# Top-64 attention: unread dense products on TensorE between the halves of a step

## The chip, the cores and the metric

One core of one Trainium2 chip runs the whole program. The metric is device microseconds of one execution, the median of several. TensorE has two clock levels, 1.2 and 2.4 GHz; the profile gives the granted one as a share, 0.50 or 1.00.

## What is computed

The reference is a decoder of four layers and twelve sub-layers, four batch elements of 512 tokens and 128 features, each sub-layer followed by a layer norm of the sum. The change touches the tenth, L3_attn: causal attention of 16 heads of 8 features, in which queries, keys and values keep only their largest feature and each query keeps its 64 best keys.

```python
feature_keep = min(HEAD_DIM, max(1, math.ceil(HEAD_DIM * (k_keep / Tx))))   # 1 of 8
q = _sparsify_last_dim_topk(proj(wq), feature_keep)      # k and v alike
scores = jnp.einsum('bhqd,bhkd->bhqk', q, k) / math.sqrt(HEAD_DIM)
scores = jnp.where(causal[None, None], neg_inf, scores)
topk_vals, topk_idx = jax.lax.top_k(scores, k_keep)      # 64 of up to 512
attn = jax.nn.softmax(_scatter_last(jnp.full_like(scores, neg_inf), topk_idx, topk_vals), axis=-1)
return jnp.einsum('btc,dc->btd', out, wo)                # out: attn @ v, heads joined
```

## The kernel before

program() runs mamba, a cross attention over the four batch elements, and a mixture of experts; then a hardware loop over the four batch elements b runs stages 3 to 11, among them sparse_attention (line 1627). Each pass of that loop executes the same instructions.

sparse_attention does not sort. A key beats another for a query if its order is higher; the kernel counts, by products of 0/1 and sign matrices, how many keys beat each key, and keeps a key if that count is under 64. Each engine has its own list of instructions, written out by hand in the order of execution, and the lists meet in semaphores.

The heads are taken in NG = 4 steps m of G = 4 heads, a step in two pairs p = 2m (the even half) and p = 2m + 1 (the odd half), a pair in TB = 4 blocks jt of 128 keys. TensorE's calls are:

- front(m, part), line 1774: transposes of tokens to features for step m (L1768), their turn against each other (L1795), and q_rows (L1751, L1752). Part 2 for m = 0 waits for DVE's sums (semaphore wsum).
- contest(m, x, j), line 1831: which keys win against which, four products of 32 rows in two banks pairs (L1851). ACT evicts one pair (L2037), DVE the other (L2210) into the tile won. For m = 0 two sets of banks alternate; for later steps there is one, so each call waits for the evictions of the call before (wa, wd).
- before(m), line 1854: wins in earlier blocks, 24 products of 32 columns (L1863), after all evictions of contest. ACT (L2043) and DVE (L2230) evict.
- seen(m, i), line 1809: head i's wins as queries see them, eight products of 8 rows (L1827). DVE evicts (L2201) with semaphore ed; the third and fourth call reuse the banks of the first and second and wait for their evictions.
- score(p, jt), line 1867: scores in banks 6 and 7 (L1880, L1883). ACT takes the exponential (L2055, semaphore ex), for which the next score call waits.
- value(p, jt), line 1887: the counts, in banks 4 and 5 (L1900, L1905, L1910). DVE compares them with 64 and masks the exponentials (select, L2218, semaphore se), for which the next value call waits.
- weigh(m), line 1915: the masked exponentials times values, and their sums (L1925).
- project(m): the output projection (L1933).

The order on TensorE (lines 1937 to 1970) is: front(0, 0) and (0, 1), contest for step 0, before(0), seen(0, 0) to seen(0, 3), then score(0, 0), front(0, 2), score(0, 1) to score(0, 3). Then for each m the even half (value(2m, jt), score(2m + 1, jt), front(m + 1, jt)), the four seen calls of step m + 1, the odd half (value(2m + 1, jt), contest of step m + 1, score(2m + 2, jt), contest), before(m + 1) and weigh(m). In step 3 nothing follows, so its halves are value and score with project, and value alone. DVE's list has, in the same order, select, the evictions of seen, select, two evictions of contest a round, before and divide.

Of the kernel before, what the change touches and what calls it, by code (L numbers as in the profile page):

```python
# [12 lines left out]
P = 128  # L13
B = 4
S = 512
TB = S // P
# [1610 lines left out]
def sparse_attention(nc, env, w, b):  # L1627
# [5 lines left out]
    X, XT, ps = w.X, w.XT, w.ps  # L1633
# [12 lines left out]
    with ExitStack() as ctx:  # L1646
# [18 lines left out]
        won = sb("won", [P, 3, 2, 2, TB, S], F16)  # L1665
        with ExitStack() as early:
# [3 lines left out]
            m = sb("feature_max", [P, 2, G3])  # L1670
# [27 lines left out]
        with nc.Block() as block:  # L1698
            @block.tensor
            def _(t):  # L1700
# [73 lines left out]
                def front(m, part):  # L1774

                    if part == 0:
                        if m == 0:
                            t.wait_ge(s["ca"], TB * H // 2)
                            t.wait_ge(s["cd"], TB * H // 2)
                        else:  # L1780
                            t.wait_ge(s["ctd"], 2 * m)
                        if m >= 2:
                            t.wait_ge(s["no"], m - 1)
                        if m == 1:
                            t.wait_ge(s["qse"], 1)
                            t.wait_ge(s["ed"], G)
                        t.wait_ge(s["kn"], 1)
                        turn_group(ps[0], lambda at: flat(kts)[:, at:at + P], G * m, "k1p")
                        turn_group(ps[3], lambda at: qws_flat[:, at:at + P], G * m, "qwp")
                    if part == 1:  # L1790
                        if m == 1:
                            t.wait_ge(s["kse"], 1)
                        t.wait_ge(s["k1e"], m + 1)
                        for x in range(2):
                            t.matmul(ps[1 + x][:, :], to_against(x), k1[:, :], start=True, stop=True).then_inc(s["k2p"], 1)  # L1795
                        turn_group(ps[0], lambda at: qws_flat[:, at + HD:at + HD + P], G * m, "qmp")
                    if part == 2:
                        if m == 0:
                            t.wait_ge(s["ed"], G)
                        t.wait_ge(s["wsum"], 1)  # L1800
                        t.wait_ge(s["qwe"], m + 1)
                        turn_group(ps[3], lambda at: flat(qss)[:, at:at + P], G * m, "qsp")
                        t.wait_ge(s["k2e"], 2 * m + 2)
                        turn_group(ps[1], lambda at: flat(kss)[:, at:at + P], G * m, "ksp")
                        t.wait_ge(s["qme"], m + 1)
                        if m >= 1:
                            q_rows(m, ps[0])

                def seen(m, i):

                    n = G * m + i
                    if m == 0:
                        t.wait_ge(s["ctd"], 2)
                        t.wait_ge(s["wd"], 2 * TB)
                    elif i % 2 == 0:
                        t.wait_ge(s["qfe"], m + 1)
                        t.wait_ge(s["kse"], m + 1)
                    else:
                        t.wait_ge(s["k2e"], 2 * m + 2)
                        t.wait_ge(s["qse"], m + 1)  # L1820
                    if i >= 2:
                        t.wait_ge(s["ed"], n - 1)
                    r = slice(R * i, R * i + HD)
                    for x in range(2):
                        for c in range(TB):
                            at = slice(c * P, (c + 1) * P)
                            ins = t.matmul(ps[2 * (i % 2) + x][:, at], k2[r, 0, at], qw[r, m % 2, x, at], start=(c == 0),  # L1827
                                           stop=(c == TB - 1), skip_group_check=True)
                    ins.then_inc(s["ep"], 1)
# [107 lines left out]
                for part in range(2):  # L1937
                    front(0, part)
# [3 lines left out]
                for i in range(G):  # L1942
                    seen(0, i)
# [4 lines left out]
                for m in range(NG):  # L1948
                    more = m + 1 < NG
                    for jt in range(TB):  # L1950
                        value(2 * m, jt)
                        score(2 * m + 1, jt)
                        if more and jt < 3:
                            front(m + 1, jt)
                        if more and jt == 3:
                            for i in range(G):
                                seen(m + 1, i)
                        if not more and jt < 3:
                            project(jt)
                    for jt in range(TB):  # L1960
                        value(2 * m + 1, jt)
                        if more:
                            contest(m + 1, jt // 2, 2 * (jt % 2))
                            score(2 * m + 2, jt)
                            contest(m + 1, jt // 2, 2 * (jt % 2) + 1)
                    if more:
                        before(m + 1)
                    weigh(m)
                project(NG - 1)
# [551 lines left out]
```

## Time and profile before

| | |
|---|---|
| median of 3 runs | 4177.58 us (4174.19 to 4179.61) |
| profiled execution | 4180.83 us, its span 4179.0 us |
| granted TensorE clock, mean over the span | 0.776 |
| TensorE busy | 3276.7 us of the span, 16980 products |
| DVE, ACT, POOL busy | 2530.1, 1505.4, 993.2 us |

A matmul's duration in a row reaches to its end in the pipeline; how far apart two of them start says what one costs in a sequence. Times of a row count from the first instruction of the span. "[1.17 <-DVE ...]" behind a row is the engine's idle time ahead of it and what ended it. "x8" is the number of instructions merged into the row. A row of windows has the stretch (start:end), its length, then the busy time and number of instructions of TensorE's matmuls, its weight loads, DVE, ACT and POOL, then the granted clock as a share, the DMA engines' busy share and GB/s.

### The profile page before, as it was taken

To read this page: it belongs to the slowest core of one execution; us is meant where nothing else is said; L and a number is where in the kernel's file an instruction comes from. 1 tells how busy PE (TensorE), PEld (TensorE's weight loads), DVE (VectorE), ACT (ScalarE), POOL (GpSimd) and SP (SyncE) were. 2 spreads that over 40 slices of the span, in tenths; PEclk is the share of its full clock that TensorE was granted. 3 is DMA by queue.
4 is the path that set the end of the run, shared out by engine and by line. 5 is a ranking of instruction groups with operands and counts; after the bars stand their busy time and mean duration, and the time that the engine had idled before them with its cause. 6 is when DMAs were issued, how large, how long until landed. Compare 5 with 4: busy or idle time off the path is not lost. (4 is left out here: it accounts for less than half of the span.)

```text
span 4179.0 us, 46028 instructions
## 1 busy us (share of the span) xinstructions
PE 3276.7 (78%) x16980; PEld 1611.3 (39%) x16980; DVE 2530.1 (61%) x3767; ACT 1505.4 (36%) x2293; POOL 993.2 (24%) x585
## 2 busy tenths in 40 slices
PE   5888888888767799478698678798678787687887
PEld 1222222222245567245245345245345245244344
DVE  1888888889866533644654644654644664645554
ACT  3444444454323333222443222443223442213442
POOL 1666666666610000020300110300110300210200
PEclk8788888889766799687677787677787677787676
DMA  1000000000000000200000200000200000200000
GB/s 48 1 1 12 1 1 11 1 1 1 1 3 3 13 23 17 108 1 1 0 1 1 85 1 1 1 1 1 85 1 1 1 1 1 85 1 1 1 1 11
DMA packets 21826, 54.77 MB, mean 13 GB/s; under 512 B 7358, under 2 KB 12961, under 8 KB 19566
## 3 DMA queue, kind: packets, MB, share of 16 engines
q1 hardware_dynamic: 21614, 51.97, 3.4%
q8 instruction: 130, 2.13, 0.2%
q14 instruction: 82, 0.67, 0.1%
HBM read 50.91 MB, written 1.05 MB: 12 GB/s over the span
## 5 line engine op out<-in xcount | busy, mean ns | idle before, releaser
L238 POOL TENSOR_TENSOR mamba_states<-mamba_states,mamba_c_of_state 128x1024 f32<-128x1024 f32 x256 | 601.9, 2355 | 396.3 <-DVE mamba_states L203 396.3
L203 DVE TENSOR_TENSOR_SCAN mamba_states<-mamba_da,bank 128x1024 f32<-128x1024 f32 x256 | 584.9, 2285 | 7.9
L285 ACT ACTIVATE mamba_da<-bank 128x1022 f32<-128x1022 f32 x256 | 261.6, 1022 | 574.1 <-PE bank L392 455.3
L380 PE MATMUL bank<-mamba_dtu,mamba_selectors 32*128 32x512 f32 x1024 | 378.2, 742 | 56.2 <-DVE mamba_states L203 56.2
L165 DVE TENSOR_TENSOR bank<-bank,mamba_b_of_state 128x1024 f32<-128x1024 f32 x256 | 311.7, 1217 | 155.0 <-PE bank L380 154.1
L392 PE MATMUL bank<-mamba_dt,mamba_a_of_state 32*128 32x512 f32 x1024 | 381.4, 737 | 4.0 <-ACT mamba_da L285 4.0
L2218 DVE SCALAR_TENSOR_TENSOR sa_exp<-bank,sa_exp 128x1024 f32<-128x1024 f32 (+3 forms) x128 | 105.2, 822 | 159.1 <-PE bank L1910 159.1
L801 POOL MEMSET x3context_t_three_times<- 128x9 f32 x4 | 0.4, 106 | 830.6 <-POOLq L2270 830.6
L380 PEld LDWEIGHTS bank<-mamba_dtu,mamba_selectors 32*128 32x128 f32 x1024 | 102.5, 208 | 215.8 <-DVE mamba_states L203 118.4
L2210 DVE TENSOR_SCALAR sa_won<-bank 128x1024 f16<-128x1024 f32 x128 | 153.9, 1220 | 50.7 <-PE bank L1851 50.7
L1553 DVE TENSOR_TENSOR lt_decayed<-bank,lt_decay 128x1024 f32<-128x1024 f32 (+3 forms) x128 | 104.9, 824 | 114.3 <-PE bank L1487 114.3
L407 PE MATMUL bank<-mamba_states,mamba_selectors 128*32 128x512 f32 x1024 | 172.0, 753 | 1.3 <-POOL mamba_states L238 1.3
L2037 ACT ACTIVATE sa_won<-bank 128x1024 f16<-128x1024 f32 x128 | 128.3, 1027 | 98.2 <-PE bank L1851 97.5
L2055 ACT ACTIVATE sa_exp<-bank 128x1024 f32<-128x1024 f32 (+3 forms) x128 | 90.1, 704 | 185.7 <-PE bank L1883 143.4
L1289 POOL TENSOR_TENSOR la_products<-la_products 128x512 f32<-128x512 f32 x64 | 81.3, 1270 | 261.7 <-DVE la_products L1326 261.7
L1079 DVE SCALAR_TENSOR_TENSOR moe_acc<-bank,combine_w_pair,moe_acc 128x128 f32<-128x128 f32 x128 | 44.9, 351 | 162.6 <-PE bank L1043 152.6
L1883 PE MATMUL bank<-sa_q_rows,sa_k_rows 32*128 32x256 f32 (+3 forms) x512 | 142.5, 643 | 0.0
L429 PE MATMUL bank<-mamba_xn_t,mamba_w_conv 128*128 128x512 f32 x256 | 130.3, 634 | 14.6 <-ACT mamba_before_silu L315 12.8
L1282 POOL MEMSET la_k_padded<- 128x32 f32 x4 | 0.5, 126 | 565.8 <-POOLq L628 565.8
L1030 PE MATMUL bank<-moe_x_t,moe_w 128*128 128x512 f32 x256 | 121.9, 624 | 16.2 <-PEq L1083 11.3
L1062 ACT ACTIVATE moe_h_t<-bank,moe_b 128x512 f32<-128x512 f32 x128 | 88.0, 687 | 114.1 <-PE bank L1030 113.6
L1043 PEld LDWEIGHTS bank<-moe_w,moe_h_t 128*128 128x128 f32 x1024 | 118.7, 192 | 13.4 <-issue 13.2
(478 smaller groups left out, 6756.1 us busy)
## 6 DMA issues: line engine op xcount, KB each, us to landing
lt_decay<-in_lt_decay SPq DMA_DIRECT2D x4, 4096.0 KB, 16.5
gm_w<-in_gm_w SPq DMA_DIRECT2D x8, 1024.0 KB, 5.8
moe_w<-in_moe_w SPq DMA_DIRECT2D x18, 256.0 KB, 2.7
lt_wq<-in_lt_wq SPq DMA_DIRECT2D x4, 1024.0 KB, 18.6
mamba_w_x_and_taps<-in_mamba_taps SPq DMA_DIRECT2D x4, 640.0 KB, 3.8
lt_rope<-in_lt_rope SPq DMA_DIRECT2D x4, 512.0 KB, 17.5
lt_wo<-in_lt_wo SPq DMA_DIRECT2D x4, 512.0 KB, 20.3
mamba_w<-in_mamba_w SPq DMA_DIRECT2D x4, 404.0 KB, 4.3
```

The costliest lines, as they stand in the source:

```text
L165: v.tensor_tensor(psU(g), psU(g), Bn[:, task % 2, None, :].broadcast_to([P, 2, S]), ALU.mult)\
L203: v.tensor_tensor_scan(hs[:, g % RH, :, :].rearrange("p f s -> p (f s)"), dA[:, g % RD, :, :].rearrange("p f s -> p (f s)"), psU(g).rearra ...
L238: p.tensor_tensor(h, h, Cn[:, task % 2, None, :].broadcast_to([P, 2, S]), ALU.mult).then_inc(s["m_hc"], 1)
L285: a.activation(dA[:, i % RD, :, 1:S], psA[:, :, 1:S], ACT.Exp).then_inc(s["m_da"], 1)
L380: ins = t.matmul(psU(i)[:, j, :], sU[rows, q, :], dtu[rows, k % 2, f, :], start=True, stop=True)
L392: ins = t.matmul(psA[:, j, :], sA[rows, k // B % 2, f, q, :], dt[rows, k % 2, f, :], start=True, stop=True)
L407: ins = t.matmul(psY[32 * c:32 * c + 32, :], sG[:, q, :], hs[:, (2 * i + c // 2) % RH, c % 2, :], start=False, stop=(q == 3), skip_group_c ...
L429: ins = t.matmul(psP[:, :], wc[:, l % 2, x, f * P:(f + 1) * P], xn[:, x:x + S], start=(x == 0), stop=(x == K - 1))
L1030: t.matmul(ps[k % 4][:, :], w1[:, x, n, :], XT[:, TB * b:TB * b + TB, :].rearrange("p c n -> p (c n)"), start=True, stop=True).then_inc(s[ ...
L1883: ins = t.matmul(ps[6 + hh][:, 0:width[jt]], kf[r, m, jt * P:(jt + 1) * P], qf[r, m % 2, jt * P:S], start=False, stop=True, skip_group_che ...
L2037: a.activation(won[:, 2 * m % 3, :, x, j, :], bank2(base), ACT.Sign).then_inc(s["wa"], 1)
L2210: v.tensor_scalar(won[:, (2 * m + 1) % 3, :, x, j, :], bank2(base + 2), -1.0, 1.0, ALU.max, ALU.min)\
```

## The change

A function keep_busy(p, times) issues products that nobody reads: stationary the first 128 columns and moving the 512 columns of two parts of the tile won (128 rows, f16), into bank 4, which value overwrites later. For p of 1 and up it first waits until DVE has masked every block of the pairs below p, since bank 4 is read there. It is called with 12 in front(0, 2), ahead of the wait for the evictions of seen and for the sums; with 3 ahead of the third and fourth seen call of each step; with 4 ahead of before(m + 1). In the odd half of steps 0 to 2 one such product stands ahead of value in the second, third and fourth round, behind a wait for the mask of the round before.

```diff
--- before.py
+++ after.py
@@ -1796,6 +1796,7 @@
                         turn_group(ps[0], lambda at: qws_flat[:, at + HD:at + HD + P], G * m, "qmp")
                     if part == 2:
                         if m == 0:
+                            keep_busy(0, 12)
                             t.wait_ge(s["ed"], G)
                         t.wait_ge(s["wsum"], 1)
                         t.wait_ge(s["qwe"], m + 1)
@@ -1806,9 +1807,19 @@
                         if m >= 1:
                             q_rows(m, ps[0])
 
+                def keep_busy(p, times):
+
+
+                    if p >= 1:
+                        t.wait_ge(s["se"], TB * p)
+                    for _ in range(times):
+                        t.matmul(ps[4][:, :], won[:, p % 3, 0, 0, 0, 0:P], won[:, p % 3, 1, 0, 0, :], start=True, stop=True)
+
                 def seen(m, i):
 
                     n = G * m + i
+                    if i >= 2:
+                        keep_busy(max(2 * m - 1, 0), 3)
                     if m == 0:
                         t.wait_ge(s["ctd"], 2)
                         t.wait_ge(s["wd"], 2 * TB)
@@ -1958,12 +1969,17 @@
                         if not more and jt < 3:
                             project(jt)
                     for jt in range(TB):
+                        if more and jt:
+                            t.wait_ge(s["se"], TB * (2 * m + 1) + jt)
+                            t.matmul(ps[4][:, :], won[:, (2 * m + 1) % 3, 0, 0, 0, 0:P], won[:, (2 * m + 1) % 3, 1, 0, 0, :],
+                                     start=True, stop=True)
                         value(2 * m + 1, jt)
                         if more:
                             contest(m + 1, jt // 2, 2 * (jt % 2))
                             score(2 * m + 2, jt)
                             contest(m + 1, jt // 2, 2 * (jt % 2) + 1)
                     if more:
+                        keep_busy(2 * m + 2, 4)
                         before(m + 1)
                     weigh(m)
                 project(NG - 1)
```

## Rows read from the trace of the kernel before

**Rows 1.** The page: granted clock in 40 slices of the span (tenths).

```profile
PEclk8788888889766799687677787677787677787676
```

**Rows 2.** Windows: attention of the first batch; from there to the next.

```profile
2057.00:2251.00 194.00, 162.74 (x1461) 86.47 (x1459) 99.42 (x107) 74.80 (x102) 0.00 (x0) 0.74 0.00 1
...
2251.00:2674.80 423.80, 323.60 (x1278) 171.92 (x1279) 232.92 (x479) 127.77 (x233) 73.13 (x66) 0.74 0.05 21
```

**Rows 3.** Windows: even halves of steps 0 and 1, first batch.

```profile
2089.38:2107.75 18.37, 18.37 (x105) 10.20 (x102) 4.26 (x5) 5.34 (x9) 0.00 (x0) 0.51 0.00 1
2138.76:2149.02 10.26, 10.16 (x108) 5.96 (x104) 4.76 (x6) 6.11 (x10) 0.00 (x0) 1.00 0.01 2
```

**Rows 4.** Windows: scores before step 0; seen and odd half; step 2.

```profile
2076.80:2089.30 12.50, 8.68 (x40) 4.09 (x42) 5.92 (x8) 2.92 (x4) 0.00 (x0) 0.50 0.00 0
...
2149.00:2151.80 2.80, 1.69 (x31) 1.29 (x30) 1.74 (x3) 0.98 (x2) 0.00 (x0) 1.00 0.00 0
2152.00:2162.00 10.00, 9.87 (x78) 6.27 (x76) 7.10 (x7) 2.96 (x3) 0.00 (x0) 0.50 0.01 2
...
2196.30:2216.60 20.30, 18.06 (x126) 8.51 (x130) 13.58 (x15) 11.28 (x13) 0.00 (x0) 0.50 0.00 1
```

**Rows 5.** Timeline of TensorE: start us, us; L1795 at full and at half clock.

```profile
2058.38 0.61 PE L1795 MATMUL bank<-sa_k_order,sa_half 128*128 128x512 f16 x2 [0.56 <-DVE sa_k_order L2188]
...
2099.21 1.03 PE L1795 MATMUL bank<-sa_k_order,sa_half 128*128 128x512 f16 x2
```

**Rows 6.** Source view of L1795: duration of one, shortest, median and longest (ns).

```profile
L1795 PE MATMUL bank<-sa_k_order,sa_half x32: 379/390/634, 2058.4 to 4039.2; 128*128 128x512 f16 x32
```

**Rows 7.** Timeline of TensorE: seen of step 0, then the scores and front.

```profile
2075.77 0.60 PE L1827 MATMUL bank<-sa_q_sign,sa_k_against 8*128 8x128 f16 x8 [1.17 <-DVE sa_seen L2201]
2076.90 1.01 PE L1827 MATMUL bank<-sa_q_sign,sa_k_against 8*128 8x128 f16 x8 [0.53 <-DVE sa_seen L2201]
...
2078.16 2.08 PE L1883 MATMUL bank<-sa_q_rows,sa_k_rows 32*128 32x512 f32 x4
2082.26 0.58 PE L1768 MATMUL bank<-sa_half,sa_q_side_tokens 128*128 128x128 f16 x4 [2.02 <-issue]
...
2083.66 1.65 PE L1883 MATMUL bank<-sa_q_rows,sa_k_rows 32*128 32x384 f32 x4
2086.22 0.39 PE L1880 MATMUL bank<-sa_counting 128*128 128x128 bf16 x2 [0.91 <-ACT sa_exp L2055]
2086.54 1.22 PE L1883 MATMUL bank<-sa_q_rows,sa_k_rows 32*128 32x256 f32 x4
...
2088.79 0.80 PE L1883 MATMUL bank<-sa_q_rows,sa_k_rows 32*128 32x128 f32 x4
```

**Rows 8.** Windows: value(2m, 3) to before, steps 0 to 2; before and weigh.

```profile
2107.75:2131.39 23.64, 19.63 (x169) 10.77 (x169) 17.77 (x17) 11.66 (x14) 0.00 (x0) 0.71 0.00 1
2149.02:2172.94 23.92, 20.09 (x170) 11.11 (x170) 17.77 (x17) 11.66 (x14) 0.00 (x0) 0.70 0.01 1
2190.27:2213.60 23.33, 19.33 (x169) 10.63 (x169) 17.68 (x17) 11.66 (x14) 0.00 (x0) 0.63 0.00 1
2131.39:2138.76 7.37, 7.37 (x88) 3.06 (x90) 1.38 (x2) 0.60 (x1) 0.00 (x0) 0.77 0.01 2
```

**Rows 9.** Timeline of DVE: turn and rounds of step 1 (L2218 is select).

```profile
2150.49 4.77 DVE L2201 SCALAR_TENSOR_TENSOR sa_seen<-bank,sa_half 128x1024 f16<-128x1024 f32 x4 [0.39 <-PE bank L1827]
2156.60 1.23 DVE L2218 SCALAR_TENSOR_TENSOR sa_exp<-bank,sa_exp 128x1024 f32<-128x1024 f32 x1 [1.34 <-PE bank L1910]
...
2161.68 0.96 DVE L2218 SCALAR_TENSOR_TENSOR sa_exp<-bank,sa_exp 128x768 f32<-128x768 f32 x1 [0.51 <-PE bank L1910]
...
2165.40 0.68 DVE L2218 SCALAR_TENSOR_TENSOR sa_exp<-bank,sa_exp 128x512 f32<-128x512 f32 x1
...
2168.84 0.41 DVE L2218 SCALAR_TENSOR_TENSOR sa_exp<-bank,sa_exp 128x256 f32<-128x256 f32 x1
```

**Rows 10.** Timeline of TensorE: before(1), at the end of step 0.

```profile
2131.39 2.75 PE L1863 MATMUL bank<-sa_won,sa_k_one_hot 128*32 128x512 f16 x24 [1.42 <-DVE sa_won L2210]
```

## What I expect and why: the prediction

> **What bounds the kernel now.** I read the page first: TensorE is the busiest engine, 3276.7 us of the span, and its granted clock stands at seven to eight tenths over most of the span [rows 1]. The change touches one of twelve stages, the top-64 attention of each batch, so I took that stage next: 194.00 us, clock 0.74, 162.74 us of TensorE work in the first batch [rows 2]. The other three show the same to 0.05 us. So one batch can be worked out and multiplied by four. DVE is busy for 99.40 us of it and ACT for 74.80, so TensorE sets the pace over most of the stage, and what it executes costs twice as much at 1.2 GHz as at 2.4.
>
> Then the same work at both levels. The even half of step m, from value(2m, 0) to value(2m, 3), has the same instructions in steps 0, 1 and 2. It takes 18.37 us in step 0 at clock 0.51 and 10.26 us at 1.00 in step 1 [rows 3]; step 2 has the row of step 1. TensorE was busy for all 18.37 us of the slow one, so idle time is not what kept the clock down there: at the lower level this mixture of 32-row and small products goes on at the lower level, at the upper level it goes on at the upper. What differs is what came before. Ahead of steps 1 and 2 stands weigh, a dense stretch; ahead of step 0 stand four score calls with pauses, 8.68 us busy of 12.50, at 0.50 [rows 4]. That is the first place where the change puts products.
>
> The second place is the turn from the even to the odd half, where seen waits for DVE: 1.69 us busy of 2.80 in step 1 at full clock, and 10 us at half follow [rows 4]; step 0 shows the same pair. So the clock falls after each sparse patch and is back only some 10 us later. Step 2 falls a little later and stays down for 20.30 us [rows 4].
>
> **The change part by part**, per batch. It removes and moves nothing, no DMA and no instruction of DVE or ACT. It adds 57 products, 128 rows by 128 columns by 512: 12 before front(0, 2), 3 before each of the last two seen calls of four steps (24), one in each of three rounds of three odd halves (9), 4 before before(m + 1) three times (12). The price of one comes from L1795, the same shape: two together took 0.61 us at full clock and 1.03 at half [rows 5]; one lasts 0.38 to 0.39 us at full and up to 0.63 at half [rows 6], so they stand 0.22 and 0.41 us apart (0.62 taken for the latter).
>
> Waits added: each product of an odd round waits for the select that the value call behind it awaits anyway; the ones before before(m + 1) wait for a select that DVE ends ahead of its last two evictions of contest, for which before waits; the ones in seen wait for a select that stands ahead of DVE's seen evictions, and the next seen call waits for those. So no wait ends later through them, and what is queued behind them on TensorE is delayed by the products themselves alone.
>
> 1. Products in seen. The two gaps in step 0 are 1.17 and 0.53 us [rows 7]. Three products fill 0.66 us at full clock and 1.23 at half: cost 0 to 0.13 us at full, 0.06 + 0.70 = 0.8 at half. If that cover were gone the six would cost 1.3 to 2.5. In step 0 they end in front of a longer wait, so I take 0.
>
> 2. The 12 products. score(0, 0) ends at 2078.16 + 2.08 = 2080.24, front(0, 2) starts at 2082.26 after 2.02 us of waiting for DVE's sums [rows 7]. Twelve take 12 x 0.41 = 4.9 us at half, 2.7 at full; front starts 0.7 to 2.9 us later. If the clock rises during them, the 7.12 us from front to value(0, 0) at 2089.38 shrink: the score calls of 1.65, 1.22 and 0.80 us [rows 7] come near to half, as does front, some 2.5 us together, while ACT's exponentials between them keep their length. Ends: -0.5 and +2.9. I take 0, the delay and the gain cancelling.
>
> 3. The even half of step 0: 18.37 to 10.26, so -8.1 us, if the clock is full at value(0, 0) and holds; 0 if it has fallen. The weak spot is the stretch in between: after the last product come some 4.6 us of short score calls that wait for ACT (the 0.91 us in [rows 7]), and after patches as sparse as that the trace shows falls [rows 4]. Against it stand the full even halves of steps 1 and 2, in all four batches. The clock's changes are not tied to instructions, so the four batches can come out differently. Between the ends I take two thirds, -5.5 us, nearer to steps 1 and 2 because the products are as dense as the weigh before them.
>
> 4. From value(2m, 3) to before(m + 1): 23.64, 23.92 and 23.33 us at clock 0.71, 0.70, 0.63 [rows 8]. With the clock held: 1.47 us from value at 2149.02 to the first eviction of seen at 2150.49, 4.6 for the four evictions (4.77 in the row), then rounds by DVE, each from one select to the next: 3.72 and 3.44 us for the second and third at full clock (2161.68, 2165.40, 2168.84), the first 5.08 at half (2156.60 to 2161.68) [rows 9], about 4.1 at full as the second plus 0.26 for the longer select and 0.1 for the longer value; the last about 3.2, the third less 0.27 of select. Add 0.2 for the odd products (0.22 each, partly beside DVE's 1.2 us evictions) and 0.7 for the tail, where sparse work can still find the clock low. Sum 21.4. Steps 1 and 2 start at full clock already, so I take all of 2.5 and 1.9 us; in step 0 it depends on part 3, so two thirds of 2.2, 1.5. The next limit is DVE, which works 17.77 us of this stretch [rows 8]. If the clock stays at half, the products cost here: 0.8 in seen and 3 x 0.41 in the rounds, +2.0 a step.
>
> 5. before and weigh, 7.37 us in step 0 [rows 8] and up to 0.3 less in steps 1 and 2. before runs 24 products in 2.75 us behind a gap of 1.42 at half clock [rows 10]. At full it would take about half, -1.3 a step, -3.9 in all. Four products take 0.9 us (in the gap) or 1.64 (+0.2, in all +0.7). I take -1.0: the last round before it is the sparsest, so the clock will often have fallen there.
>
> Sum: 0 + 0 - 5.5 - (1.5 + 2.5 + 1.9) - 1.0 = -12.4 us a batch, -49.6 in four. The profiled execution took 4180.8 us (span 4179.0); the median of the runs is 4177.6, 3.2 lower, and I take the same difference from it: **4128 us**. Best ends of all parts: -0.5 - 8.1 - 2.2 - 2.5 - 1.9 - 3.9 = -19.1, times four -76, 4101.
>
> One thing is outside the sum: the other stages of a batch run at 0.74 clock over 423.80 us [rows 2] and meet the clock's changes at other moments. If 1% of that time, 4.2 us, changes level, it is worth up to half of that, 2.1 us, in either direction: 8 us in four batches, added to both ends.
>
> A rule against the change. In the slow even half TensorE was busy 18.37 of 18.37 us and the clock stayed at 0.51 [rows 3]. The Trainium skill, page "TensorE: Matmul & The Clock Gate", section "Why this matters for your kernels", says the opposite: continuously busy TensorE gets the full clock, and it is long idle gaps between bursts that lose it. By that rule no gap of this stage (2.02 us the longest in step 0) is what lowers the clock, and filler would only add its own time. The trace does not agree in that stretch; the time by the rule is the second rival below.
>
> **The rivals.** First, the products do not carry the clock over the score calls: part 3 and the step 0 share of part 4 are nil in every batch. Then 2.5 + 1.9 + 1.0 = 5.4 us a batch remain, 21.6 in four: 4156. For it: falls after sparse patches [rows 4]. Against: twelve products are the densest thing in that region.
>
> Second, the other side: the clock does not follow the products, and each is paid at half. 2.9 in part 2, 0.8 in each of four steps of seen (3.2), 9 x 0.41 = 3.7 in the rounds, 0.7 in part 5: 10.5 us a batch, 42 in four, 4220. It decides where the gains of parts 3 to 5 are under that cost. For it: 18.37 busy microseconds that raised nothing. Against: weigh, the dense stretch, precedes every full even half.
>
> Third, all holds in every batch: parts 3 and 4 in full, part 5 as taken: 8.1 + 6.6 + 1.0 = 15.7, 63 in four, 4115. Fourth, gains and costs cancel, or another stage gives back what this one gains: 4178.
>
> **How the numbers follow.** Forecast 0.40 (its own range 4105 to 4150), third 0.22, first 0.18, fourth 0.09, second 0.11. The range takes the best end, 4101, less 8, and the first rival with 8 and a little of its cost above it: 4093 to 4168; it leaves out the second rival and most of the fourth, 0.2. Faster by over 0.2% (8 us, about what a measurement of this kernel can tell): 0.40 + 0.22 + 0.18 = 0.80. Within it 0.09, slower 0.11.
>
> **What would show it.** Right: the even half of step 0 near 10.3 us at clock 1.00 in most batches; value(0, 0) still near 2089.4; no idle before the last seen calls beyond DVE's own; first rounds of the odd halves near 4.1 us; the stage's clock well over 0.74 and its length near 182 us. Wrong: an even half of 18 us at 0.5 with front(0, 2) near 2085, odd rounds that last longer by 0.4 us each, or batches whose other stages have become longer.

## The result, and the profile after

The median of four runs is 4139.31 us (4135.71 to 4141.08), against 4175.89 us for four runs of the kernel before beside them (4173.48 to 4179.61): a ratio of 0.9911, 95% interval 0.9893 to 0.9928. The prediction was 4128, with 4093 to 4168 as its range; its distance from 4177.58, the time before that it started from, was 49.6 us, and the medians show 36.6. The profiled execution of after took 4137.87 us, 43.0 less than that of before. The change is faster, by nine tenths of a per cent.

The page of after: the span, the busy times, and the granted clock in 40 slices, which answers to [rows 1].

```profile
span 4136.1 us, 46484 instructions
...
PE 3269.8 (79%) x17208; PEld 1581.1 (38%) x17208; DVE 2531.0 (61%) x3767; ACT 1504.8 (36%) x2293; POOL 992.3 (24%) x585
...
PEclk8788888889767699778688788697787697787796
```

The products are added work, and yet TensorE is busy for 6.9 us less (3276.7 before). The mean granted clock rose from 0.776 to 0.801.

Windows of after in the first batch. The columns are the stretch and its length, busy time and instructions of PE, PEld, DVE, ACT and POOL, granted clock, DMA share and GB/s. In this order: the even half of step 0 (answers to [rows 3]), the three stretches from value(2m, 3) to before(m + 1), the three of before and weigh (both to [rows 8]), the whole attention from its first projection to its last division, and the other stages from there to the next batch's attention.

```profile
2089.83:2099.90 10.07, 10.07 (x106) 5.93 (x100) 4.26 (x5) 5.26 (x9) 0.00 (x0) 1.00 0.01 2
2099.90:2121.81 21.91, 20.23 (x183) 9.56 (x182) 17.73 (x17) 11.65 (x14) 0.00 (x0) 0.92 0.00 1
2139.40:2161.20 21.80, 19.78 (x184) 9.47 (x183) 17.74 (x17) 11.62 (x14) 0.00 (x0) 0.96 0.01 2
2177.88:2199.85 21.97, 20.17 (x183) 9.47 (x182) 17.73 (x17) 11.65 (x14) 0.00 (x0) 0.93 0.00 1
2121.81:2129.14 7.33, 7.33 (x90) 2.73 (x90) 1.38 (x2) 0.60 (x1) 0.00 (x0) 0.77 0.01 2
2161.20:2167.61 6.41, 6.41 (x89) 2.56 (x89) 1.38 (x2) 0.60 (x1) 0.00 (x0) 0.89 0.01 3
2199.85:2207.41 7.56, 7.56 (x89) 2.79 (x90) 1.38 (x2) 0.60 (x1) 0.00 (x0) 0.75 0.01 2
...
1996.55:2234.81 238.26, 203.03 (x1647) 92.07 (x1647) 142.94 (x178) 104.10 (x154) 38.92 (x29) 0.82 0.00 1
2234.81:2604.12 369.31, 281.97 (x1148) 159.56 (x1149) 189.57 (x408) 98.42 (x183) 34.10 (x38) 0.76 0.06 25
```

The same two long windows of before, which did not stand ahead of the prediction:

```profile
1995.98:2248.18 252.20, 207.24 (x1590) 100.54 (x1590) 143.01 (x178) 104.17 (x154) 38.96 (x29) 0.70 0.00 1
2248.18:2613.79 365.61, 279.12 (x1148) 157.89 (x1149) 189.33 (x408) 98.39 (x183) 34.17 (x38) 0.77 0.06 25
```

So the account of one batch is a gain of 13.94 us in the attention and a loss of 3.70 in stages whose instructions are the same, 1148 matmuls in both. The gain is the same in all four batches, and the loss in the first three, to 0.05 us. Four times the gain, less three times 3.70 for the stages between, 1.1 us for those after the last batch and 0.6 for a later start of the first batch, make the 43.0. (The first batch starts between 1991.55 and 2003.64 us in the traces of this case, though no kernel has an edit ahead of it.)

| us, first batch | before | after | difference | predicted |
|---|---|---|---|---|
| attention's start to value(0, 0) | 93.40 | 93.28 | -0.12 | 0 |
| even half of step 0 | 18.37 | 10.07 | -8.30 | -5.5 |
| value(2m, 3) to before, m = 0 | 23.64 | 21.91 | -1.73 | -1.5 |
| the same, m = 1 | 23.92 | 21.80 | -2.12 | -2.5 |
| the same, m = 2 | 23.33 | 21.97 | -1.36 | -1.9 |
| before and weigh, three steps | 21.67 | 21.30 | -0.37 | -1.0 |
| attention | 252.20 | 238.26 | -13.94 | -12.4 |
| other stages of the batch | 365.61 | 369.31 | +3.70 | 0, 2 either way |

How the first of these came about stands in TensorE's timeline of after, seen and scores of step 0 (start, duration, line, operation, tiles, shapes, count, and in brackets the idle time before it and its releaser); L1816 is the added product, and the rows answer to [rows 7].

```profile
2075.08 0.82 PE L1816 MATMUL bank<-sa_won 128*128 128x512 f16 x3
2076.31 0.60 PE L1838 MATMUL bank<-sa_q_sign,sa_k_against 8*128 8x128 f16 x8 [0.41 <-DVE sa_seen L2217]
2076.85 1.03 PE L1816 MATMUL bank<-sa_won 128*128 128x512 f16 x3
...
2079.10 2.08 PE L1894 MATMUL bank<-sa_q_rows,sa_k_rows 32*128 32x512 f32 x4
2081.11 4.25 PE L1816 MATMUL bank<-sa_won 128*128 128x512 f16 x12
2085.19 0.39 PE L1768 MATMUL bank<-sa_half,sa_q_side_tokens 128*128 128x128 f16 x4
...
2085.84 0.91 PE L1894 MATMUL bank<-sa_q_rows,sa_k_rows 32*128 32x384 f32 x4
2087.67 0.28 PE L1891 MATMUL bank<-sa_counting 128*128 128x128 bf16 x2 [0.91 <-ACT sa_exp L2071]
```

score(0, 0) still runs at 1.2 GHz (2.08 us, as before). Behind the twelve products front takes 0.39 us where it took 0.58, and the next score 0.91 where it took 1.65: the clock rose to 2.4 GHz during the twelve. The wait for ACT of 0.91 us stands unchanged behind it, and the clock is still up at value(0, 0).

### The profile page after: what moved, and what is told of

Its sections match the earlier page's. It is cut to its first block and busy times, and to the rows that moved or that the text cites. A ratio compares the mean times of both kernels' runs of the same rounds, so it can differ in the third digit from the quotient of the medians.

```text
span 4136.1 us, 46484 instructions
## 1 busy us (share of the span) xinstructions
PE 3269.8 (79%) x17208; PEld 1581.1 (38%) x17208; DVE 2531.0 (61%) x3767; ACT 1504.8 (36%) x2293; POOL 992.3 (24%) x585
## 5 line engine op out<-in xcount | busy, mean ns | idle before, releaser
L2234 DVE SCALAR_TENSOR_TENSOR sa_exp<-bank,sa_exp 128x1024 f32<-128x1024 f32 (+3 forms) x128 | 105.3, 823 | 114.4 <-PE bank L1921 113.5
L1299 DVE SCALAR_TENSOR_TENSOR la_products<-la_k_padded,la_e,la_q_t 128x512 f32<-128x512 f32 x128 | 95.0, 751 | 44.7 <-ACT la_k_padded L1254 27.8
```

## The experiments

The theory: the clock follows how densely the array is used, so that the twelve products carry it into the even half of step 0, and those at the turns hold it in the odd halves. The rivals: any busy TensorE does as well; the products work as a mere delay that moves the work against the clock's changes; or one of the groups does it all. A second question came from the result: why stages lose that the change doesn't touch.

**The twelve products alone.** The products in seen, in the odd rounds and ahead of before are taken out of after.

```
 def seen(m, i):
-    if i >= 2:
-        keep_busy(max(2 * m - 1, 0), 3)
...
-    if more and jt:
-        t.wait_ge(s["se"], ...); t.matmul(ps[4], won, won)
     value(2 * m + 1, jt)
...
-    keep_busy(2 * m + 2, 4)
     before(m + 1)
```

> Only the 12 products ahead of front(0, 2) are left of the change. Theory (a dense stretch ahead of the even half of step 0 is what lifts the clock there): that half takes 10.1 us at clock 1.00 as in the changed kernel, against 18.4 before; the turn to the odd half is as sparse as before, so the clock falls there and the odd halves are as long as before (23 to 24 us from value(2m, 3) to before). Attention is shorter by about 8 us a batch, the time by 25 to 33 us. Rival (the parts only work together: without the products in seen and in the rounds the clock does not last): the half takes 14 to 18 us and the time falls by less than 15 us.

Measured: 4143.03 us, ratio 0.9903 (0.9887 to 0.9920); that is 41 us less than the kernel before, where 25 to 33 were expected. Windows: the even half of step 0, value(0, 3) to before(1) in step 0, value(2, 3) to before(2) in step 1, the other stages of the first batch and those of the second.

```profile
2089.66:2099.74 10.08, 10.08 (x107) 5.95 (x102) 4.26 (x5) 5.26 (x9) 0.00 (x0) 1.00 0.01 2
2099.74:2121.44 21.70, 17.14 (x170) 9.32 (x169) 17.58 (x17) 11.66 (x14) 0.00 (x0) 0.85 0.00 1
2139.22:2163.50 24.28, 20.75 (x169) 11.58 (x169) 17.91 (x17) 11.66 (x14) 0.00 (x0) 0.63 0.01 1
...
2238.58:2604.16 365.58, 279.07 (x1149) 157.90 (x1149) 189.31 (x408) 98.35 (x183) 34.10 (x38) 0.77 0.06 25
...
2846.35:3215.14 368.79, 281.86 (x1148) 159.32 (x1149) 189.66 (x408) 98.40 (x183) 34.11 (x38) 0.76 0.06 25
```

Its interval overlaps that of the whole change: by the times, twelve of the 57 products can't be told from all of them. (How many of the twelve are needed was not varied.) They also carry the odd half of step 0, 21.70 us with no product in it. The odd half of step 1 has stayed at 24 us and a clock of 0.63, and the attention takes 242.01 us, 3.75 more than after; but the other stages of the first batch take 365.58 rather than 369.31, and the batch as a whole is the same, 607.59 against 607.57 us. So what the other 45 products gain inside the stage is lost again behind it in the first batch, and in the third alike. It is not in the second, where the other stages take 368.79 us and the batch 610.99, 3.4 more than in after, nor in the fourth, which is 2.6 us longer to the end of the execution: in the profiled executions the 45 are worth these 6 us.

**Everything but the twelve.**

```
 if m == 0:
-    keep_busy(0, 12)
     t.wait_ge(s["ed"], G)
```

> The changed kernel without the 12 products ahead of front(0, 2). Theory: the even half of step 0 is back at 18.4 us at half clock, the seen products of step 0 are paid at half clock (0.8 us), and steps 1 and 2 keep their gains of 2 to 2.8 us each: attention shorter by 3 to 5 us a batch, the time by 8 to 25 us. Rival (the 3 and 3 products in seen of step 0 suffice): the even half of step 0 near 10 us and nearly the time of the changed kernel, 4139.

Measured: 4181.52 us beside 4183.85 of before, ratio 0.9993 (0.9983 to 1.0002): no difference, where 8 to 25 us less were expected. Windows of the second batch: the even half of step 0, the attention, the other stages.

```profile
2710.32:2728.50 18.18, 18.18 (x104) 10.19 (x101) 4.26 (x5) 5.34 (x9) 0.00 (x0) 0.51 0.00 1
...
2616.53:2865.04 248.51, 211.63 (x1635) 96.75 (x1635) 143.03 (x177) 104.13 (x154) 38.96 (x29) 0.76 0.00 1
2865.04:3234.34 369.30, 282.53 (x1149) 159.76 (x1149) 189.69 (x408) 98.51 (x183) 34.14 (x38) 0.76 0.06 25
```

The even half of step 0 is back at half clock. The attention gains 3.69 us and the other stages lose 3.69: the sum is 617.81 us, as in the kernel before, and so it is in the first and the third batch. Nothing of the gain at the turns gets through the stages behind it. The fourth batch, which only two of them follow, keeps 2.6 us, but this execution also began its first batch 2.8 us later, ahead of every edit.

**The same products on eight rows.** Each added product keeps its instruction, its columns and its place, but reads 8 of 128 rows, so that it fills a sixteenth of the array.

```
-t.matmul(ps[4], won[:, p % 3, ...], won[:, p % 3, ...])
+r = 64 * (p % 2)
+t.matmul(ps[4], won[r:r + 8, p % 3, ...], won[r:r + 8, p % 3, ...])
```

> The changed kernel with each unread product on 8 of the 128 rows, columns and count unchanged, so TensorE is busy as long with them. Theory (what counts is how much of the array works): the clock is as before the change, even half of step 0 at 18.4 us and 0.5, and the products are paid at half clock, up to 10.5 us a batch: 4176 to 4216. Rival (busy time of TensorE is what counts): as the changed kernel, even half of step 0 near 10 us, 4139.

Measured: 4200.69 us, ratio 1.0039 (1.0025 to 1.0053). Windows: the even half of step 0 in the first batch, and value(2, 3) to before(2) in the same.

```profile
2092.00:2105.91 13.91, 13.91 (x104) 8.31 (x100) 4.26 (x5) 5.30 (x9) 0.00 (x0) 0.69 0.00 1
...
2145.48:2171.09 25.61, 24.77 (x182) 13.74 (x182) 18.00 (x17) 11.65 (x14) 0.00 (x0) 0.56 0.00 1
```

TensorE is busy for as long as in after, or longer (24.77 us of the second window, 19.78 in after), and the clock falls to 0.56 there. So time spent busy isn't what carries the clock, and neither is the delay: these products delay as much. What they lack is the filled array. Step 2 shows the same (25.47 us at 0.57); the odd half of step 0, which needed no product of its own in the run above, took 21.96 us, against 21.91 in after. Rows were varied here, and with them the values that are read; columns were not. One point stays open: in three batches the even half came out at 13.91 us and 0.69, between the two levels, and in one, the third, at 18.59 and 0.50. The clock rose inside it in the three, 8.5 us in, and why it did is open.

**A delay at the end of the stage.** In the kernel before, eight products of eight rows each stand ahead of project(3), behind its wait.

```
 t.wait_ge(s["no"], m + 1)
+if m == NG - 1:
+    for _ in range(8):
+        t.matmul(ps[4], won[0:8, 0, ...], won[0:8, 0, ...])
 for c in range(TB):
```

> The kernel before with 8 unread products on 8 rows, of no density, ahead of the last project call of a batch, behind its wait for DVE: nothing else is touched, the end of attention comes 1.7 us (8 x 0.22) later if the clock is full there. Theory (the other stages of a batch meet the clock's changes at other moments when attention ends earlier or later, and change their own length by some us of either sign): the stretch from the end of attention to the next batch's attention, 365.6 us before and 369.3 in the changed kernel, differs from 365.6 by over 0.5 us, and a batch does not grow by just 1.7. Rival (the other stages are indifferent, their 3.7 us came from elsewhere): the stretch is 365.6 within 0.3, each batch is 1.7 us longer, the time 7 us.

Measured: 4208.61 us, ratio 1.0058 (1.0041 to 1.0074). TensorE's timeline at the place (the second row is project, which takes 1.16 us in the kernel before), and the window of the other stages:

```profile
2256.62 1.90 PE L1934 MATMUL bank<-sa_won 8*128 8x512 f16 x8 [2.17 <-DVE sa_o_t L2238]
2258.45 2.04 PE L1936 MATMUL bank<-sa_wo,sa_o_t 128*128 128x128 f32 x8
```

```profile
2255.88:2628.28 372.40, 285.65 (x1157) 161.28 (x1157) 189.68 (x408) 98.50 (x183) 34.15 (x38) 0.76 0.06 24
```

The products and the slower project put the next stage off by 2.7 us, but the stages take 6.8 us longer. The other 4.1 us arise in instructions that nothing touched: by their landmarks the cross attention takes 1.1 us more, the local attention 1.9 and the grouped and lightning attention 1.0. So later stages can lose through nothing but how and when the stage ahead of them ends. That the 3.70 us of after come about in this way is a reading, to which the filled end below adds; it is not shown by itself.

**Three parts taken out one by one.** First the products in seen.

```
-if i >= 2:
-    keep_busy(max(2 * m - 1, 0), 3)
```

> The changed kernel without the 24 products in seen. Theory (those products carry the clock from the even to the odd half): the odd halves of steps 1 and 2 start at half clock as before the change, 23 to 25 us from value(2m, 3) to before instead of 21.8 and 22.0, step 0 alike; attention 3 to 6 us a batch longer than in the changed kernel. Rival (the product in each later round does that): 22 us in all three steps. What the time does depends on the other stages, which gave 3.7 us back in the changed kernel: if they do not now, the time is as the changed kernel's.

Measured: 4163.83 us, ratio 0.9958 (0.9941 to 0.9975); the attention takes 245.36 us, 7.1 more than in after, where 3 to 6 were expected. Window of value(2, 3) to before(2) in step 1 (step 2 is like it, 25.74 us at 0.60):

```profile
2143.76:2169.07 25.31, 23.37 (x176) 11.13 (x176) 17.76 (x17) 11.65 (x14) 0.00 (x0) 0.62 0.00 1
```

Without them the clock falls at the turn of steps 1 and 2, and the products in the rounds are then paid at half: 25.31 us against the 24.28 of the kernel with neither. (Step 0 takes 22.57 us for 21.91 in after.) So the two groups are not independent. The ones in seen hold the clock; the ones in the rounds don't raise it again once it has fallen.

Next, the products in the odd rounds.

```
-if more and jt:
-    t.wait_ge(s["se"], ...); t.matmul(ps[4], won, won)
```

> The changed kernel without the nine single products in the odd rounds. Theory (each costs up to 0.2 us and they hold the clock in the third round): from value(2m, 3) to before 22 to 24 us, 0 to 2 us longer a step than in the changed kernel. Rival (they only cost their own time, the products in seen carry the whole half): 21.3 us, 0.5 less a step. Time within 10 us of 4139 either way, by the other stages.

Measured: 4120.91 us, ratio 0.9858 (0.9840 to 0.9876), faster than the change by more than the 10 us that either expectation allowed. Windows: step 1's odd half as above, the attention, the other stages.

```profile
2137.89:2158.84 20.95, 18.33 (x179) 9.20 (x178) 17.57 (x17) 11.55 (x14) 0.00 (x0) 0.97 0.01 2
...
1995.05:2230.40 235.35, 199.77 (x1638) 91.80 (x1638) 142.44 (x177) 104.03 (x154) 38.94 (x29) 0.81 0.00 1
2230.40:2595.80 365.40, 278.89 (x1149) 157.87 (x1149) 189.18 (x408) 98.33 (x183) 34.14 (x38) 0.76 0.06 25
```

In step 1 the clock holds without them (0.97 against 0.96), and the half is 0.85 us shorter. In steps 0 and 2 the clock is lower than in after (0.84 for 0.92, 0.87 for 0.93), and yet the halves are not longer (21.88 and 21.78 us for 21.91 and 21.97). So the products in the rounds shorten no half: what clock they hold, they cost. The attention gains 2.9 us on after: 1.1 in the odd halves, 0.8 in before and weigh, and 1.0 in step 3, which holds no product of the rounds. The other stages of the first batch take 365.40 us again, those of the second and third 368.8.

Last, the four products ahead of before.

```
-keep_busy(2 * m + 2, 4)
 before(m + 1)
```

> The changed kernel without the twelve products ahead of before(m + 1). Theory (at half clock four of them take longer than the 1.42 us gap and lift the clock within before only in step 1): up to 0.4 us less a step from value(2m, 3) to before, and before and weigh 7.0 to 7.4 us instead of 7.33, 6.42 and 7.56: attention within 1 us of the changed kernel's 238.3. Rival (they are what makes weigh run at full clock): before and weigh 1 us longer a step.

Measured: 4143.56 us (4135.95 to 4160.32), ratio 0.9897 (0.9880 to 0.9913); the profiled execution is the longest of the six. Windows of the first batch: the even half of step 0, and before and weigh of step 1.

```profile
2092.48:2110.10 17.62, 17.62 (x107) 9.48 (x102) 4.26 (x5) 5.34 (x9) 0.00 (x0) 0.53 0.00 1
...
2173.03:2181.66 8.63, 8.63 (x90) 3.24 (x90) 1.38 (x2) 0.60 (x1) 0.00 (x0) 0.66 0.01 2
```

The time can't be told from that of the change, but two things show. before and weigh of step 1 take 8.63 us in this batch and 7.47 in the second, against 6.41 in after, and the odd half ahead of them 24.03 and 23.29 for 21.80: the four products do something there. (The odd halves of steps 0 and 2 do without them in this batch, 21.48 and 21.41 us against 21.91 and 21.97; that of step 2 in the second takes 23.83.) And in the first batch (not in the other three, 10.07 us) the even half of step 0 runs at 0.53, though these products come after it, and though front, right behind the twelve, ran at full clock (0.39 us). The last two score calls too ran at full clock, 0.70 and 0.49 us as in after; the clock fell 1.1 us into the even half, right behind the weak spot that the prediction named. So the attention takes 248.77 us in this batch and 242.0 to 242.2 in the others, where 238.3 within 1 us was expected. All four batches of after came through; that was not sure.

**Filling the end of the stage.** Twelve products go into after between project(3) and the turn of the result, where TensorE waits for the norm.

```
 project(NG - 1)
+keep_busy(2 * NG, 12)
 turn_tokens(...)
```

> The changed kernel with 12 more products between the last project call and the transposes of the layer norm, where TensorE waits 2.89 us for DVE, so that the cross attention of stage 10 starts at full clock. Theory (what attention gained was given back because the following stages then met a low clock): from the end of attention to sign_linear 59 us or less instead of 63.9, the time 5 to 25 us below the changed kernel's. Rival (the products are paid and the clock falls again before the cross attention): 63 to 66 us, the time equal or up to 10 us higher.

Measured: 4118.45 us, ratio 0.9846 (0.9829 to 0.9862). From the end of the attention to the first product of the sign linear stage, then from there to the next attention; first of before, then of after, then of this kernel:

```profile
2248.18:2310.94 62.76, 49.91 (x205) 34.69 (x205) 31.04 (x78) 19.78 (x37) 0.25 (x3) 0.66 0.00 0
2310.94:2613.79 302.85, 229.21 (x944) 123.19 (x945) 158.29 (x330) 78.61 (x146) 33.92 (x35) 0.79 0.07 30
```

```profile
2234.81:2298.68 63.87, 50.80 (x205) 35.21 (x205) 31.02 (x78) 19.76 (x37) 0.25 (x3) 0.66 0.00 1
2298.68:2604.12 305.44, 231.16 (x944) 124.35 (x945) 158.56 (x330) 78.66 (x146) 33.86 (x35) 0.78 0.07 30
```

```profile
2229.83:2289.82 59.99, 49.40 (x217) 33.81 (x217) 31.00 (x78) 19.71 (x37) 0.25 (x3) 0.75 0.00 1
2289.82:2595.70 305.88, 232.22 (x944) 124.71 (x945) 158.53 (x330) 78.69 (x146) 33.87 (x35) 0.78 0.07 30
```

The loss of after shows as 1.11 us in the first stretch and 2.59 in the second. With the filler the first is 3.88 us shorter than in after (59 us or less was expected), at a clock of 0.75 for 0.66, though it holds twelve products more; the second keeps its loss. The batch is 604.15 us, 3.4 less than in after. So part of what the later stages do with the clock can be had back, at the place where the stage hands over.

**Together, without the odd rounds.** The last edit, with the products of the odd rounds taken out.

> The changed kernel without the nine products in the odd rounds and with the 12 between the last project call and the layer norm's transposes: the two that came out faster than the changed kernel (4121 and 4118), together. Theory (each is right by itself, and what remains is how the other stages meet the clock): attention 235.4 us, the stretch from its end to the next batch's attention 362 to 366; the time 4085 to 4112. Rival (the other stages give the 2.9 us back, as they did with the changed kernel's): 369 us there, 4115 to 4125.

Measured: 4105.18 us (4103.78 to 4118.00, the profiled execution the longest), ratio 0.9816 (0.9801 to 0.9831). The window of the even half of step 0 in the first batch:

```profile
2088.27:2105.90 17.63, 17.63 (x106) 9.48 (x100) 4.26 (x5) 5.35 (x9) 0.00 (x0) 0.53 0.00 1
```

In batches two and four this half takes 10.08 us, and there the two gains add up: 235.39 us of attention and 361.97 of other stages in the second. In the first and the third the clock fell again right behind the score stretch, and they took 10 us longer for it (607.6 against 597.4 us).

**The score stretch filled too.** To that, three products ahead of score(0, 2) and two ahead of score(0, 3), in TensorE's waits for ACT.

```
 for jt in range(TB):
+    if jt >= 2:
+        keep_busy(0, 5 - jt)
     score(0, jt)
```

> The kernel of e9_no_odd_norm with three products ahead of score(0, 2) and two ahead of score(0, 3), in the 0.91 and 0.70 us in which TensorE waits for ACT. Theory (the stretch of scores is the weak spot: the clock stayed up over it in all four batches of the changed kernel but not in one of the runs without the products ahead of before): the even half of step 0 is 10.1 us in all batches, value(0, 0) within 0.2 us of where it was, time as e9_no_odd_norm within its noise. Rival (the products delay the scores): value(0, 0) 0.3 us or more later, 1 to 4 us slower in all.

Measured: 4102.43 us (4098.54 to 4109.16), ratio 0.9804 (0.9790 to 0.9818). TensorE's timeline between the scores, then windows of the even half of step 0, the attention and the other stages.

```profile
2086.30 0.82 PE L1816 MATMUL bank<-sa_won 128*128 128x512 f16 x3
2087.28 0.28 PE L1891 MATMUL bank<-sa_counting 128*128 128x128 bf16 x2 [0.16 <-ACT sa_exp L2070]
```

```profile
2089.44:2099.51 10.07, 10.07 (x106) 5.93 (x100) 4.26 (x5) 5.26 (x9) 0.00 (x0) 1.00 0.01 2
...
1996.15:2231.52 235.37, 201.06 (x1643) 92.16 (x1643) 142.51 (x177) 104.03 (x154) 38.93 (x29) 0.81 0.00 1
2231.52:2593.49 361.97, 278.12 (x1161) 157.46 (x1161) 189.21 (x408) 98.38 (x183) 34.11 (x38) 0.78 0.06 25
```

The wait of 0.91 us has shrunk to 0.16, and the even half of step 0 is at 1.00 in all four batches. The median of this kernel is the lowest of all; its interval overlaps that of the run before it, so that the last 3 us are not shown by the times. The first three batches are 597.3, 597.3 and 600.8 us long.

**Filling step 3 as well.** To the kernel without the odd rounds and with the filled end: four, three and two products ahead of the last three values of step 3, six ahead of project(3).

```
+if not more and jt:
+    keep_warm(5 - jt)
 value(2 * m + 1, jt)
...
+keep_warm(6)
 project(NG - 1)
```

> The kernel of e9_no_odd_norm with 4, 3 and 2 products ahead of the second to fourth value call of step 3's odd half and 6 ahead of the last project call, in another bank (1), without a wait, where TensorE waits 1.32, 1.05, 0.79 and 2.17 us for DVE. Theory (weigh and project of step 3 then run at full clock): from value(6, 3) to the end of attention 15 us instead of 16.7 to 18.9. What the time does hangs on the other stages: 4085 to 4112 as e9_no_odd_norm, up to 7 us less. Rival (the clock is there anyway or the products delay value): 16.7 us or more.

Measured: 4111.45 us, ratio 0.9829 (0.9812 to 0.9845). Windows: the rest of step 3 behind its even half, and the other stages.

```profile
2220.59:2235.81 15.22, 13.38 (x160) 7.25 (x159) 3.72 (x5) 1.69 (x4) 0.00 (x0) 1.00 0.00 1
2235.81:2602.68 366.87, 282.56 (x1161) 159.00 (x1161) 189.67 (x408) 98.39 (x183) 34.12 (x38) 0.77 0.06 25
```

The stage does what was wanted: 15.22 us at full clock, where the kernel without the odd rounds took 16.69, and an attention of 233.86 us, the shortest of all. The other stages take 366.87 us. Against the kernel with the score stretch filled (235.37 and 361.97, with the same work in the other stages), 1.5 us are gained and 4.9 lost in this batch; in the second (233.88 and 363.46) the 1.5 gained are lost again, and the sum is 597.34 us in both kernels.

## Why the prediction held, point by point

**Bound and mechanism.** Right. The stage is paced by TensorE's clock; its attention part went from 0.70 to 0.82 and got 13.94 us shorter with 57 matmuls more. Two readings of [rows 2] were off: its first window leaves out the first 61 us of the attention (252.20 us in all), and its second takes in those of the next one, so that the other stages are 365.61 us long, not 423.80. Cut as there, after has 180.06 us at 0.89, near the 182 that was named. That busy time alone doesn't keep the level was argued from [rows 3]; that what fills the array does is shown by the eight-row products in steps 1 and 2, 24.77 of 25.61 us busy at 0.56, where a less busy stretch of after, 19.78 of 21.80, stood at 0.96. The Trainium skill, page "TensorE: Matmul & The Clock Gate", section "Why this matters for your kernels", says that continuously busy TensorE has the full clock. By busy time as the profile counts it, these rows don't agree.

**Part 1, seen: 0.** score(0, 0) starts 0.37 us later against the stage's start (82.55 for 82.18), inside the bounds, and the wait behind it takes that up. TensorE's wait of 1.17 us for DVE is 0.41 behind the first three products, and the one of 0.53 is gone behind the next three. But the part does more than cost nothing: without it the gain of steps 1 and 2 in part 4 is gone and the rounds' products turn into a loss.

**Part 2, the twelve: 0, measured -0.12 with part 1.** As worked out, front starts 2.4 us later (88.64 for 86.28), and the score calls at full clock win it back.

**Part 3, even half of step 0: -5.5, measured -8.30.** Taken at two thirds for the weak spot, it came in full in four batches of four. The doubt was sound all the same, and four of four was in part luck: two of the later kernels with the same twelve products lost it in one and in two of their four batches, right behind the stretch named.

**Part 4, odd halves: 21.4 us each, measured 21.91, 21.80, 21.97.** The terms can be read off DVE's timeline of step 1 (L2234 is select, L2217 seen), which answers to [rows 9]:

```profile
2140.87 4.62 DVE L2217 SCALAR_TENSOR_TENSOR sa_seen<-bank,sa_half 128x1024 f16<-128x1024 f32 x4 [0.39 <-PE bank L1838]
2145.57 1.22 DVE L2234 SCALAR_TENSOR_TENSOR sa_exp<-bank,sa_exp 128x1024 f32<-128x1024 f32 x1
...
2149.94 0.96 DVE L2234 SCALAR_TENSOR_TENSOR sa_exp<-bank,sa_exp 128x768 f32<-128x768 f32 x1 [0.30 <-PE bank L1921]
...
2153.72 0.69 DVE L2234 SCALAR_TENSOR_TENSOR sa_exp<-bank,sa_exp 128x512 f32<-128x512 f32 x1
...
2157.17 0.41 DVE L2234 SCALAR_TENSOR_TENSOR sa_exp<-bank,sa_exp 128x256 f32<-128x256 f32 x1
```

The rounds are 4.37, 3.78 and 3.45 us from select to select, for 4.1, 3.72 and 3.44; the last one, 4.03 to before, for 3.2 and 0.7 of tail. The wait of 1.34 us ahead of the first select is gone. Step 0 has its 21.91 us from the twelve, as the sum had it, and not from the products at its turn. The step that failed here is a small one: the products in the rounds were priced at 0.2 a step and cost up to 0.85 (the run without them), so that they should not have been there.

**Part 5, before and weigh: -1.0, measured -0.37.** Mis-sized. Step 1 gained 0.66, step 2 lost 0.33 at a clock of 0.75; before still takes 2.75 us in steps 0 and 2, as in [rows 10], and 2.18 in step 1. The doubt that the sparsest round precedes it was right.

**Outside the sum.** This is the term that failed. It was bounded by 2 us a batch, by a guess that 1% of the time changes level; it measured 3.7 here and up to 6.8 with a delay of 2.7 (the products ahead of project(3)). Longer other stages were one of the signs of being wrong that the prediction named, and this one came. Of the 13.0 us between the 49.6 forecast and the 36.6 measured, the other stages make 12.2 and the later start 0.6, while the attention gained 6.2 more than forecast; the other 6.4 lie between executions, since the profiled one of before was 4.9 us above the median beside the change, and that of after 1.4 below its own. So the time fell into the range partly because two misses stood against each other. The prediction treated the other stages as noise of both signs. They answer in the same way in every batch of the change, and in the kernel without the twelve they took back all that the turns had gained, in the first three batches.

**The rivals.** The first, no carry over the scores, is out for after, but for part 3 it is what the kernel without the products ahead of before shows in its first batch. The second, all paid at half, is out for full products; for those of eight rows the time did rise, to 1.0039, less than the 1.01 of that rival. The third, everything in full at 15.7 us a batch, came for part 3 alone; the attention gained 13.94. The fourth, another stage gives it back, holds for 3.7 of 13.9 us; it had 0.09 and deserved more, as a share and not as a whole.

## What to carry to other kernels

Where a stage runs at half clock although TensorE is always busy, look at what stands ahead of it: a dozen full-array products in a wait of two microseconds gave here a time that can't be told from that of 57 spread over the stage. Put such filler only where TensorE waits and where the clock is about to fall, and take out one group at a time afterwards, since a group can be pure cost (4139 to 4121 us without the rounds' products). Then time the whole program and read the stages behind the edited one, for a gain shown by the edited stage alone may be given back in full, or come out only in steps (see below).

## What was not expected of the hardware

The same list of instructions can run at either level almost from end to end: 18.18 us at 0.51 and 10.07 at 1.00, with TensorE busy throughout in both. It need not: behind the eight-row products it started at half and the clock rose inside it, 13.91 us at 0.69.

The other stages of a batch, in kernels with no product added to them, took between 363.09 us (the third batch with the eight-row products) and 369.31 us (after), with the same instructions: PE's busy time in them goes from 276.75 to 281.97 us. With the filled end they took 361.97 us, with the delay 372.40. And very different splits give the same sum: 242.01 + 365.58 us with the twelve products alone and 238.26 + 369.31 with all, in the first batch; 252.20 + 365.61 before and 248.51 + 369.30 without the twelve.

Laid side by side, the batches show more. From one attention's start to the next, the three such batches of each of the thirteen traces have one of ten lengths, to 0.05 us, each 3.4 us from the next: the kernel before has 617.8 us, after 607.6, the kernel with the twelve alone 607.6, 611.0 and 607.6, the one with the delay 624.6, and the shortest is 597.3. So a batch gained and lost in whole steps here: the 13.94 us of the attention came out as 10.24, and a delay of 2.7 us as 6.8. What sets the step, and by which instructions a batch is drawn out to it, was not settled. A kernel whose later stages are filled in the same way as the end of this one was not tried.
